# Routed rows added in PSUM by fp32 matmuls with a diagonal of routing weights

## The edit

Each shared unit's sum now goes to a bank of its own (banks 0 to 3) and its accumulation stays open. GpSimd writes 16 diagonals of 128 x 128, the identity times one column of `cw`, over a part of `qk` once the last scores are done. After all units TensorE adds each tile's two returned rows to its bank, by a matmul with the diagonal as the stationary operand. VectorE adds the complete bank to `xin`. The 16 combinations and the four earlier additions are gone.

```diff
+        weights_on = qk[:, 0, :, :, :].rearrange("p m g t -> p (m g t)").rearrange("p (c q) -> p c q", q=P)
...
             if w >= 2:
                 if ORDER[w - 2][0] == ROUTED:
                     engine.wait_ge(ys_read, routed_to(w - 2))
-                else:
-                    engine.wait_ge(y_done, shared_to(w - 2))
...
             assert sent >= 2 * TILES
+            pool.wait_ge(cw_done, 1)
+            pool.wait_ge(s1_ready, 2 * UNITS_A)
+            pool.wait_ge(s2_ready, 2 * UNITS_A)
+            for c in range(2 * TILES):
+                pool.tensor_scalar(weights_on[:, c, :], id_f[:, :], cw[:, c:c + 1], None, ALU.mult).then_inc(weights_set, 1)
             pool.wait_ge(inverse_done, 1)
...
-                step(dve.tensor_reduce(cw[:, :], weighed[:, :, :], AX.X, ALU.add))
+                dve.tensor_reduce(cw[:, :], weighed[:, :, :], AX.X, ALU.add).then_inc(cw_done, 1)
...
-            def add_up(w):
-                f = ORDER[w][1]
-                dve.wait_ge(down_ready, w + 1)
-                dve.tensor_tensor(xin[:, 2 * f:2 * f + 2, :], ps[:, 6 + w % 2, :].rearrange("p (n d) -> p n d", n=2),
-                                  xin[:, 2 * f:2 * f + 2, :], ALU.add).then_inc(y_done, 1)
-            def combine(f):
-                dve.wait_ge(y_done, f + 1)
-                dve.wait_ge(back_in[f], 16)
-                for t in (2 * f, 2 * f + 1):
-                    for n in range(2):
-                        c = n * TILES + t
-                        ins = dve.scalar_tensor_tensor(xin[:, t, :], back[:, 2 * t + n, :], cw[:, c:c + 1], xin[:, t, :],
-                                                       ALU.mult, ALU.add)
-                        if n == 0:
-                            step(ins)
-                ins.then_inc(combined, 1)
+            def add_up(f):
+                dve.wait_ge(summed, f + 1)
+                dve.tensor_tensor(xin[:, 2 * f:2 * f + 2, :], ps[:, f, :].rearrange("p (n d) -> p n d", n=2),
+                                  xin[:, 2 * f:2 * f + 2, :], ALU.add).then_inc(combined, 1)
...
-                if w >= 1 and ORDER[w - 1][0] == SHARED:
-                    add_up(w - 1)
             h_low(UNITS - 1)
-            add_up(UNITS - 2)
-            for f in range(TILES // 2 - 1):
-                combine(f)
-            add_up(UNITS - 1)
-            combine(TILES // 2 - 1)
+            for f in range(TILES // 2):
+                add_up(f)
...
                 (kind, n), bank = ORDER[w], 6 + w % 2
-                y_free(pe, w)
+                if kind == ROUTED:
+                    y_free(pe, w)
                 if kind == SHARED:
+                    bank = n
+                    pe.wait_ge(s2_done, PAIRS)
...
-                                           start=(kind == ROUTED and m == 0 and i == 0 and k == 0), stop=(m == 1 and k == 1),
+                                           start=(kind == ROUTED and m == 0 and i == 0 and k == 0), stop=(kind == ROUTED and m == 1 and k == 1),
...
                 down(w - 1)
+            pe.wait_ge(weights_set, 2 * TILES)
+            for f in range(TILES // 2):
+                pe.wait_ge(back_in[f], 16)
+                for i in range(2):
+                    t = 2 * f + i
+                    for n in range(2):
+                        mm = pe.matmul(ps[:, f, i * DIM:(i + 1) * DIM], weights_on[:, n * TILES + t, :], back[:, 2 * t + n, :],
+                                       start=False, stop=(n == 1), skip_group_check=True)
+                mm.then_inc(summed, 1)
```

More of the change, by code:

```diff
@@ L287, in moe_attention_block @@
         h_done = sem("h_done")
-        y_done = sem("y_done")
+        cw_done = sem("cw_done")
+        weights_set = sem("weights_set")
+        summed = sem("summed")
         stored = sem("stored")
```

## The program it belongs to

```python
x  = L0_attn_x                                   # (4, 256, 256) fp32
xn = _layernorm(x, axis=-1)
# attention: 16 heads of 16, causal softmax, then
attn_out = out @ Wo + bo
# experts: scores of 8, the top 2 per token, their weights as cw[token, expert]
y = jnp.zeros((T, D))
for e in range(E):
    y = y + _expert(xt, w1[e], w2[e], w3[e], cw[:, e])
z = _expert(xt, sw1, sw2, sw3)                   # the shared expert
return x + attn_out + (y + z)
```

## Where the time went without the edit

| | |
|---|---|
| time, median of 3 (us) | 184.04 |
| the profiled execution's own time (us) | 184.03 |
| its span in the trace (us) | 182.3 |
| TensorE matmul busy (us) | 161.1 (88%) |
| VectorE busy (us) | 132.8 (73%) |
| ScalarE busy (us) | 90.4 (50%) |
| GpSimd busy (us) | 85.9 (47%) |
| chain that ended last | PE 72%, DVE 18%, issue 4%, DMA 2%, ACT 2%, POOL 1% |

### Its profile

How to read it: one execution, slowest core, us unless ns; L and a number is a source line. 1 busy time by engine, 2 the same in 40 slices (tenths; PEclk the granted TensorE clock), 3 DMA queues, 4 the chain that set the end, 5 groups by cost and what they waited for, 6 DMA issues and landing times.

```text
span 182.3 us, 4501 instructions
## 1 busy us (share of the span) xinstructions
PE 161.1 (88%) x1617; PEld 115.6 (63%) x1617; DVE 132.8 (73%) x361; ACT 90.4 (50%) x184; POOL 85.9 (47%) x142
## 2 busy tenths in 40 slices
PE   7989999799999989899998999848999999779900
PEld 2458888555566756566765667626888888468800
DVE  1886977788786697987689976344878887534694
ACT  5696202141277785857654355532667676541000
POOL 6333755495068422488888730000066767670000
PEclk9999999999999999999999999996999999999985
DMA  4992357969003865408228426023255322233933
GB/s 109 367 371 68 116 103 147 127 168 171 2 2 68 186 218 178 146 5 249 77 77 202 146 90 204 32 61 112 63 150 189 114 97 88 88 115 106 372 129 115
DMA packets 20112, 24.73 MB, mean 136 GB/s; under 512 B 3115, under 2 KB 17435, under 8 KB 19963
## 3 DMA queue, kind: packets, MB, share of 16 engines
q1 hardware_dynamic: 17243, 19.17, 38.1%
q0 software_dynamic: 1872, 5.11, 8.0%
q10 hardware_dynamic: 976, 0.17, 0.5%
HBM read 13.04 MB, written 12.12 MB: 138 GB/s over the span
## 4 chain that ended last, share of the span: by engine, by line
PE 72%; DVE 18%; issue 4%; DMA 2%; ACT 2%; POOL 1%
PE ps L1205 10%; PE ps L1151 8%; PE ps L1333 8%; PE ps L1379 6%; PE ps L1284 6%; PE ps L1219 5%; PE ps L1352 4%; PE ps L1161 4%; PE ps L1192 4%; DVE xin L1086 3%; PE ps L1311 3%; PE ps L1368 3%; PE ps L1291 2%; PE ps L1237 2%; DVE top L804 2%
## 5 line engine op out<-in xcount | busy, mean ns | idle before, releaser
L507 POOL DMA_INDIRECT yt<-p_t,token_row x23 | 22.0, 958 | 35.5 <-ACT p_t L710 31.6
L619 ACT ACTIVATE p_t<-ps 128x768 f32<-128x768 f32 x32 | 25.8, 806 | 22.6 <-PE ps L1219 22.6
L1205 PE MATMUL ps<-qk 32*128 32x128 f32 (+1 forms) x256 | 29.6, 348 | 0.0
L1219 PE MATMUL ps<-qk 32*128 32x256 f32 (+1 forms) x256 | 29.5, 347 | 0.0
L1219 PEld LDWEIGHTS ps<-qk 32*128 32x128 f32 x256 | 21.8, 184 | 2.7 <-issue 1.7
L464 POOL TENSOR_SCALAR_AFFINE_SELECT p_t<-p_t 128x512 f32<-128x512 f32 x24 | 15.2, 650 | 17.2 <-ACT p_t L619 17.0
L803 DVE TENSOR_REDUCE top<-ps 128x2 f32<-128x256 f32 x32 | 13.5, 422 | 12.3 <-PE ps L1205 11.8
L804 DVE TENSOR_REDUCE top<-ps 128x2 f32<-128x512 f32 x32 | 21.8, 680 | 0.0
L1205 PEld LDWEIGHTS ps<-qk 32*128 32x128 f32 x256 | 16.7, 185 | 6.8 <-issue 6.8
L501 POOL DMA_INDIRECT xs<-xn,dest x16 | 15.7, 984 | 4.2 <-issue 4.2
L1333 PE MATMUL ps<-w,parts_s 128*128 x92 | 16.4, 322 | 1.4 <-DVE parts_s L1041 1.4
(11 more groups left out here) (179 smaller groups left out, 311.2 us busy)
## 6 DMA issues: line engine op xcount, KB each, us to landing
work<-xs SPq DMA_DIRECT2D x11, 256.0 KB, 2.7
xs<-zero SPq DMA_DIRECT2D x3, 768.0 KB, 4.4
scratch<-work SPq DMA_DIRECT2D x8, 256.0 KB, 4.8
qk<-scratch SPq DMA_DIRECT2D x16, 128.0 KB, 4.3
p_t<-yt SPq DMA_DIRECT2D x4, 512.0 KB, 5.4
w<-in_w SPq DMA_DIRECT2D x1, 1584.0 KB, 9.2
out<-xin SPq DMA_DIRECT2D x4, 256.0 KB, 2.1
flat<-in_w SPq DMA_DIRECT2D x1, 832.0 KB
```

Of the source, the lines that this page charges most:

```text
L507: pool.indirect_dma_start(yt[:, :], bass.IndirectOffsetOnAxis(ap=token_row[:, 2 * n + i:2 * n + i + 1], axis=0), y_s[:, n % YS, i, :], Non ...
L619: act.activation(p_t[:, u % RING, i:i + 2, 0:SPARE], ps[:, 4 + i:6 + i, 0:SPARE], ACT.Exp, scale=HD ** -0.5).then_inc(exp_done, 1)
L1205: mm = pe.matmul(ps[:, i, s * P:s * P + (s + 1) * P], qk[r, b, 0, g, s * P:(s + 1) * P], qk[r, b, 1, g, 0:(s + 1) * P], start=False, stop= ...
L1219: mm = pe.matmul(ps[:, 4 + i, s * SEQ:s * SEQ + (2 - s) * P], qk[r, b, 1, g, s * P:(s + 1) * P], qk[r, b, 0, g, s * P:], start=(s == 0 and ...
```

## Forecast, written ahead of the run

TensorE was taken to bound the kernel through the last shared unit, and VectorE to end it. The last addition moves from 179.68 to 181.1, 1.4 to 1.5 us later, same store behind: 185.5 us, range 184.9 to 186.2.

## On the chip

The kernel now needs 0.77% more time.

The change made the kernel slower. The ratio of the times after to before is 1.0077, with a 95% interval of 1.0051 to 1.0104; applied to 184.04 us this is 185.5 us (185.0 to 186.0). The medians of 16 executions each, 183.91 and 184.44 us, lie closer together than the ratio says, because the executions of both kernels fall on levels up to 2 us apart and the medians took different ones: level against level the change costs about 1.5 us (the lowest took 182.13 and 183.66, the ten highest before 183.75 to 184.35, the six highest after 185.12 to 185.67). Both profiled executions have a drop of the granted clock at 125 us: they took 184.03 and 185.56 us, with spans of 182.3 and 183.8.

A forecast was written before the change was run, and what follows sets the result against it.

The forecast's parts named there:

- The sum: Kernel's end: last unit through at 173.5, TensorE's new matmuls 4 x 1.73 = 6.92 us to 180.4, last addition ends at 181.1.
- Returning rows don't hold TensorE up: TensorE's tail: VectorE already took the first returned row at 171.55 and the twelfth by 177.1; TensorE wants groups no earlier or about then.
- GpSimd's products: 16 products of 128 columns, about half of 0.55 us each, near 5 us in all, fitting GpSimd's 26 us wait before 132.81.
- The additions out of VectorE's loop freed nothing: VectorE's loop over the units: the additions that leave it freed nothing TensorE waited for.
- The way to the other side: Tail matmuls at half the projection's time, diagonals loading beside them: TensorE ends near 177.0, kernel about 182.0 us; faster given 0.05.

## Review

### Why the prediction was right, and where it was off

**The main cause.** The change put 16 fp32 matmuls in series behind TensorE's last shared unit, where they took 6.92 us, and one addition of 0.69 us follows them. Before, VectorE's combinations ran beside TensorE's last unit and ended 6.17 us after it; now the last addition ends 7.63 us after it. TensorE, busy 7.00 of the 7 us from 165 to 172 in both kernels, had no idle time to take them earlier. The difference of 1.46 us, with 0.09 us from earlier, is the whole growth of the span from 182.3 to 183.8 us. With one of each token's two rows left out (8 matmuls in place of 16) the tail took 3.56 us, and with half of the columns in each of the 16 it took 3.59 us: the end follows the number of columns that TensorE streams. With the change undone for two of the four pairs of tiles the last addition ended 4.59 us after TensorE's last unit.

**The sum held, term by term.** The forecast was a start at 173.5, four groups of 1.73 us to 180.4, and a last addition that ends at 181.1 us. The trace shows 173.59, 180.52 and 181.23. The pace was taken from the output projection's fp32 matmuls of the same shape, 1.73 us for 8 recorded ones, and the new ones ran at 6.92 for 32. One reading beside the sum was off: TensorE was said to bound the kernel before until its last unit ends at 173.51, but the chain that ended last passes to VectorE at 170.94, after the third unit, and stays there to the end of the last combination:

```profile
170.03 0.89 PE ps L1379 x8
170.94 0.04 DVE xin L1076
```

That changes no term, as both ends of the sum were taken as times in the trace. By the Trainium skill's page "TensorE: Matmul & The Clock Gate", Part 2, "Back-to-back issue gap", the isolated spacing of matmuls at full clock is N/2.4 + 2.5 ns, and in a stream of loads and matmuls one matmul of 128 columns takes 81 ns. An estimate from that formula is 109 ns for 256 columns and 56 for 128. The recorded pieces of these fp32 matmuls took more, 216 and 112 ns at full clock, about twice the estimate at both sizes, and what the end of this kernel costs follows the measured ones.

**Returning rows don't hold TensorE up.** The forecast argued this from VectorE having taken them without a gap; the chain after has no wait for a load. It holds for this pace and order only. With one row of each token left out, the weight loads for the last pair waited 0.23 us for its rows, and with half of the pairs back on VectorE, where the tail started at 171.60 us, they waited 0.54 us, and the last addition came 0.41 us later for it.

**GpSimd's products.** Their size was off. The forecast took half of the 0.55 us of a product of 256 columns, 5 us in all; they took 0.59 us each and 9.30 us together. A product of half the columns cost no less, though the two differ also in that the wider one applies two operations and this one a single one. The conclusion stood with less room than the 26 us of idle time promised: the last scores came 7.85 us into it, the products took 9.30, and GpSimd waited 8.91 us more after them. Nothing was lost by them: the kernel before with only these products added took 182.80 us against 182.74 on the same chip, and its last combination ended 0.11 us earlier in the trace.

**The additions out of VectorE's loop freed nothing.** VectorE's subtraction for the last shared unit waited 2.36 us for ScalarE's copy where it had waited 0.37 before, at practically the same time (169.05 and 168.96 us), and TensorE's last unit ended at 173.60 in place of 173.51 us. The line of the kernel before:

```profile
168.96 0.69 DVE L1068 TENSOR_TENSOR work<-ps,work 88x512 f16<-88x512 f32 x1 [0.37 <-ACT work L698]
```

**The time.** The forecast of 185.5 us meets the ratio of 1.0077 on 184.04 us and the profiled execution's 185.56 us. But the median of the 16 executions after, 184.44 us, and ten of the 16 lie below the range of 184.9 to 186.2. The unspoken step there was to take 184.04 us, and with it the drop of the clock near 125 us in the profile, as what every execution has: the 16 executions of the kernel before took 182.13 to 184.35 us. The expected difference of 1.4 to 1.5 us was right (1.53 us between the two lowest executions); the range left this spread out.

**The way to the other side** was a tail at half the projection's time, with the diagonals loaded beside the matmuls, and 182.0 us. The loads do overlap in the records (one began every 0.114 us with 128 columns, though each is recorded with 192 ns), but that made nothing faster than the projection: at 256 columns the pace was its 0.216 us for each recorded matmul.

### What to carry to other kernels

Before work is moved from one engine to another, ask when each of them may start it: VectorE's combinations overlapped TensorE's last unit, while TensorE, busy without a gap until then, could do the same sums only behind it. At the end of a kernel, compare the time from the last common event to the end for each engine (here 6.17 us on VectorE, 7.63 on TensorE, 4.59 with half on each) and not the sums of busy time. The duration of an fp32 matmul of the same shape elsewhere in the trace, taken from the chain and not from the records' means (216 ns against 379), was the right price here.

### What the runs showed of the hardware beyond expectation

The granted clock isn't the same in every execution of one kernel. TensorE sits idle for 2.1 us up to about 124 us in all six traces. In the kernel after the clock then fell to its half level of 1.2 GHz (0.59 and 0.55 are means of stretches with both levels); in the run in which one of each token's two rows was left out, whose program is the same up to its tail, it did not. It fell in four of the six traces, in that of the kernel before too. The stretches from 123 us of the kernel after: bounds, us, busy time and count of PE, PEld, DVE, ACT and POOL, granted clock, DMA share, GB/s.

```profile
123.00:125.00 2.00, 1.00 (x8) 0.87 (x9) 0.85 (x2) 0.34 (x1) 1.00 (x2) 1.00 0.38 126
125.00:127.00 2.00, 2.00 (x12) 1.53 (x11) 1.04 (x2) 0.72 (x2) 0.00 (x0) 0.59 0.51 131
127.00:129.00 2.00, 2.00 (x10) 1.52 (x9) 1.93 (x7) 1.19 (x2) 0.00 (x0) 0.55 0.00 0
```

The same of the run with one row of each token left out:

```profile
123.00:125.00 2.00, 1.02 (x8) 0.88 (x9) 0.84 (x2) 0.35 (x1) 0.99 (x2) 1.00 0.36 128
125.00:127.00 2.00, 2.00 (x18) 1.69 (x16) 1.32 (x3) 1.34 (x4) 0.00 (x0) 1.00 0.51 131
127.00:129.00 2.00, 1.74 (x14) 1.12 (x12) 1.97 (x6) 1.00 (x3) 0.00 (x0) 1.00 0.35 119
```

Both reached this point within 0.02 us of each other (a matmul group at 124.00 and at 123.98), and the tail began at 173.59 in the one and 172.37 in the other: the drop cost 1.2 us. This is most of the spread between executions: of the 16 of the kernel after, the six with a mean granted clock of 0.987 to 0.991 took 185.12 to 185.67 us and the ten with 0.997 or more 183.66 to 184.49. The Trainium skill's page "TensorE: Matmul & The Clock Gate", Part 1, says that the throttled state is the default and that activity releases it, and that the number of matmuls which run throttled at a kernel's start varies from run to run. These traces show such a variation in the middle of a kernel, between the levels 0.50 and 1.00; at its start the granted clock of the kernel after is 1.00. No run here tells whether the change alters how often the clock drops.

A further 0.8 us arise earlier in five of the six traces. The run with the change undone for two of the four pairs began its matmul group at 119.30 in place of 120.08 us, though its program is the same up to there. The difference is one wait of TensorE for VectorE. The kernel after:

```profile
94.75 0.71 DVE L923 TENSOR_SCALAR bound<-bound 128x9 int32<-128x9 int32 x1
99.33 0.41 PE L1278 MATMUL ps<-id_f,o_c 128*128 128x128 f32 x2 [0.76 <-DVE att L979]
```

The same two operations in the run with the change undone for two pairs:

```profile
94.61 0.17 DVE L924 TENSOR_SCALAR bound<-bound 128x9 int32<-128x9 int32 x1
98.54 0.41 PE L1303 MATMUL ps<-id_f,o_c 128*128 128x128 f32 x2
```

A VectorE instruction on 9 numbers of each partition took 0.71 us in the one and 0.17 in the other, and TensorE's wait of 0.76 us is gone. In both it ran beside one of GpSimd's indirect DMAs. It isn't this instruction alone: in the kernel before with the products added it took 0.17 us too, but a later one took 0.92 in place of 0.34, and the wait was 0.71. Why now one and now another is stretched isn't shown.

The other surprise is the load of a stationary operand. It is recorded at 190 ns in the tail with 256 columns and at 192 in that with 128, where a load and a matmul together take only 112 ns. Successive loads overlap in the records.
